# Gated attention and expert block: residual matmuls of the first batch issued behind the scores, warming matmuls spread out, copies reordered

## Chip, cores and metric

The kernel runs on one core of a Trainium2 chip. The metric is the device time in microseconds of one execution, from launch to end; the median of a few runs is compared.

## The reference, cut to what matters

```python
# x: (4, 256, 256), ctx: (4, 256, 64); four batches of 256 tokens
def xattn(h, adj_raw, Wq, Wk, gamma_raw):
    Q, K = h @ Wq.T, h @ Wk.T                       # four heads of 16, summed over heads
    sim = Q K^T / (sqrt(16) * 4)                    # (b, 256, 256)
    threshold = top_k(sim, 76)[..., -1:]            # the 76th largest of each row
    A = sigmoid(sim) * (sim >= threshold)
    A = (A + A.swapaxes(-1, -2)) * 0.5
    gamma = sigmoid(gamma_raw)
    return (1 - gamma) * adj_raw + gamma * A        # adj_raw is the layer-normed x

x = x + tanh(g_xattn) * xattn(ctx, layernorm(x), Wq, Wk, gamma_raw)
y = layernorm(x)
# 8 experts of width 176, the best 2 of a softmax over y @ gate_w.T, renormalised,
# and one shared expert of width 704, scaled by sigmoid(y @ shared_gate_w)
x = x + tanh(g_ffn) * (moe(y) + shared(y) * shared_gate(y))
```

## The kernel before, in words

Each batch of 256 tokens is two tiles (r = 0, 1) of 128 rows. Every engine has its own program, and semaphores tie them together; the order on each engine is written out by hand.

**Attention part of a batch.** TensorE makes queries and keys in one product (`query_key`), then the two tiles of scores (`similarity`, L313). VectorE finds the 76th largest of each row with ten rounds of a maximum of eight (L685) and a replacement (L689), `topk_rounds`. ScalarE makes the tanh of the scores (`tanh_sim`). VectorE then makes the adjacency `adj` (L697): tanh where the score is at or above the threshold. The new x, x2, is a residual base (x scaled and shifted, made by ScalarE in `residual_base`, L554) plus `adj` plus its transpose. For the first batch TensorE adds all three in PSUM: `first_x2` multiplies the base by the identity (L325), `adj` by the identity (`straight`, L328) and the transposed tiles (`turned`, L332/L328). The line numbers of the profile stand beside the code below.

**From x2 to y.** VectorE takes mean and variance (`first_stats`), GpSimd raises the variance to -1/2 (`first_rstd2`, L929; for later batches `rstd2`, L933 and L935), VectorE makes y (L727, L732; later L762), TensorE transposes it (L346, L351; later L365).

**Feed-forward part.** All products are fp32 split into a high and a low part of the reduced-precision type: weights `w_hi` (ScalarE, `weights_hi`, L517) and `w_lo` (GpSimd, `weights_lo`, L941), y and the hidden layer alike (`hidden_hi`, L607; `hidden_lo`, L947). A batch has nine slots m = 0 to 8 of up to two chunks of 128 hidden columns; slot s = 9g + m belongs to batch g. In slot s TensorE does `gate_up(s)` (L417), then `down(s - 2)` (L448, L450, L456). ScalarE does silu, VectorE multiplies (`hidden`), and from slot 3 on also by the combine weights `c_sb` (L821), which are spread over the partitions by a DMA, `spread_c`. The attention part of batch g + 1 is worked in among the slots of batch g: rounds of the search on VectorE in slots 0 to 5, x2, statistics and y in slot 7, the transposes of y in slot 8 behind `gate_up`.

**Weights.** `PIECES` are 13 pieces (0 to 12) of 1024 columns (the last has 512), loaded into a ring of five (`raw`) by SP's queue. Load n waits for `wlo_done` of piece n - 5, and `spread_c(0)` stands in the queue between piece 11 and piece 12. The first `EARLY` = 7 pieces are split ahead of the slots: GpSimd makes `w_lo` of `QUIET` = 5 of them, then the two powers of `first_rstd2`, waits for y, and makes the other two. Piece `EARLY` + m is split in slot m of the first batch, on GpSimd behind `hidden_lo(m)`. `gate_up` and `down` of the first batch wait for the pieces they use: `gate_up(8)` uses piece 12, `gate_up(7)` piece 10, `down(2)` piece 6.

**Warming.** `keep_warm(n)` issues n bf16 matmuls of 512 columns of zeros (L481) into a bank that is free. They stand at the start (7), behind the first query and key product (3), behind the search's seventh-from-last step (7, `WARM_TOPK`), behind x2 (4) and between the transposes of y (1).

In the early part ScalarE does: tanh of the first scores, `w_hi` piece 1, the six copies of queries and keys of batches 1 to 3 (L521, L524), `w_hi` piece 2, residual base, then the copies of the scores between further pieces.

Of the kernel before, what the change touches and what calls it, by code (L numbers as in the profile page):

```python
# [33 lines left out]
P = 128  # L34
NB, NTOK, D, DC = 4, 256, 256, 64
# [8 lines left out]
ROUNDS = (TOPK + 7) // 8  # L44
# [17 lines left out]
CONST = C_GW + KD * CW  # L62
WCOLS = PIECE * (len(PIECES) - 1) + 512
RING = 5
EARLY = 7
QUIET = 5


WARM_LOAD, WARM_COPY, WARM_TOPK, WARM_STATS, WARM_Y = 7, 3, 7, 4, 1


def place(kind, chunk):
# [31 lines left out]
def build(nc, x, qk_in, const, wpack, out):  # L104
# [4 lines left out]
    with ExitStack() as ctx:  # L109
        def sb(name, shape, dt=F32):  # L110
            return ctx.enter_context(nc.sbuf_tensor(name, shape, dt))

        def sem(name):
            return ctx.enter_context(nc.semaphore(name))

        def bank(name):
            return ctx.enter_context(nc.psum_tensor(name, [P, 512], F32))


        gate_ps = [bank("gate0"), bank("gate1")]  # L120
        up_ps = [bank("up0"), bank("up1")]
        sim_ps = bank("sim_ps")
# [12 lines left out]
        ident = const_sb[:, 0:P]  # L135
# [4 lines left out]
        idle = sb("idle", [P, 512], mybir.dt.bfloat16)  # L140
# [13 lines left out]
        base0 = sb("base0", [P, 2, D])  # L154
# [28 lines left out]
        qk0_in, ctx_in, const_in = (sem(n) for n in ("qk0_in", "ctx_in", "const_in"))  # L183
# [9 lines left out]
        tscal_done, q_copied, sim_copied, tanh_done, th1_done, base_done = (sem(n) for n in (  # L193
            "tscal_done", "q_copied", "sim_copied", "tanh_done", "th1_done", "base_done"))
# [3 lines left out]
        zeroed, xstat_step, mv1_done, topk_step, adj_done, x2a_done, x2_done = (sem(n) for n in (  # L198
            "zeroed", "xstat_step", "mv1_done", "topk_step", "adj_done", "x2a_done", "x2_done"))
        stat2_step, mv2_done, y_done, ylo_done, route_step, dz_done, comb_done = (sem(n) for n in (  # L200
            "stat2_step", "mv2_done", "y_done", "ylo_done", "route_step", "dz_done", "comb_done"))
        t2_done, hid_done, shared_added, out_done, k_copied, shared_done = (sem(n) for n in (
            "t2_done", "hid_done", "shared_added", "out_done", "k_copied", "shared_done"))
        first_rows_done = sem("first_rows_done")
        lg_copied, tail_lo_done = sem("lg_copied"), sem("tail_lo_done")
        x2_ready, x2_copied, var_ready = sem("x2_ready"), sem("x2_copied"), sem("var_ready")
# [6 lines left out]
        def later_sim_bank(b):  # L213
            return {1: sim_ps, 2: down_ps[0], 3: up_ps[1]}[b]

        def sim_bank(b, r):

            if b == 0:
                return (misc_ps, down_ps[1])[r][:, 0:NTOK]
            return later_sim_bank(b)[:, r * NTOK:(r + 1) * NTOK]  # L220
# [4 lines left out]

        def x2_of_first(r):

            return (gate_ps, up_ps)[r][1][:, 0:D]

        def yT_of_first(r, k):  # L230

# [16 lines left out]
        def qk_bank(b):  # L248
            return (up_ps[1], gate_ps[0], gate_ps[1], up_ps[0])[b]
# [51 lines left out]
        def _(pe):  # L301
            def query_key(b, ps):

                pe.matmul(ps[:, 0:NTOK], w_qk, ctxT[:, b * NTOK:(b + 1) * NTOK],
                          start=True, stop=True).then_inc(qk_ready, 1)

            def similarity(b):

                pe.wait_ge(q_copied, b + 1)
                pe.wait_ge(k_copied, b + 1)  # L310
                for r in range(2):
                    i = 2 * b + r
                    pe.matmul(sim_bank(b, r), qT[:, i * P:(i + 1) * P], kT[:, b * NTOK:(b + 1) * NTOK],  # L313
                              start=True, stop=True).then_inc(sim_ready, 1)

            def first_x2():

                pe.wait_ge(topk_step, 4 * (ROUNDS - 1) - 2)
                pe.wait_ge(const_in, 16)
                pe.wait_ge(base_done, 2)  # L320
                pe.wait_ge(q_copied, 3)
                pe.wait_ge(k_copied, 3)
                pe.wait_ge(sim_copied, NB - 1)
                for r in range(2):
                    pe.matmul(x2_of_first(r), ident, base0[:, r, :], start=True, stop=False, skip_group_check=True)  # L325

                def turned(c, r):
                    return pe.matmul(x2_of_first(r)[:, c * P:(c + 1) * P], adj[:, c, r * P:(r + 1) * P], ident,  # L328
                                     start=False, stop=(c == 1), skip_group_check=True)

                def straight(r):
                    return pe.matmul(x2_of_first(r), ident, adj[:, r, :], start=False, stop=False, skip_group_check=True)  # L332

                pe.wait_ge(adj_done, 1)
                straight(0)
                turned(0, 0)
                pe.wait_ge(adj_done, 2)
                turned(1, 0).then_inc(x2_ready, 1)
                turned(0, 1)
                straight(1)  # L340
                turned(1, 1).then_inc(x2_ready, 1)
# [134 lines left out]
                        last = high_times_both(1, r)  # L476
                last.then_inc(down_done, 1)

            def keep_warm(n):
                for _ in range(n):  # L480
                    pe.matmul(gate_ps[0][:, :], idle[:, 0:P], idle[:, :], start=True, stop=True)  # L481

            pe.wait_ge(zeroed, 1)
            keep_warm(WARM_LOAD)
            pe.wait_ge(qk0_in, 16)
            query_key(0, qk_bank(0))
            keep_warm(WARM_COPY)
            similarity(0)
            pe.wait_ge(ctx_in, 16)
            for b in range(1, NB):  # L490
                query_key(b, qk_bank(b))
            for b in range(1, NB):
                similarity(b)
            pe.wait_ge(topk_step, 4 * (ROUNDS - 4))
            keep_warm(WARM_TOPK)
            first_x2()
            keep_warm(WARM_STATS)
            first_transpose_y()
# [14 lines left out]
        def _(act):  # L513
            def weights_hi(n):
                w = min(PIECE, WCOLS - n * PIECE)
                act.wait_ge(raw_in[n % RING], 16 * (n // RING + 1))
                act.activation(w_hi[:, n * PIECE:n * PIECE + w], raw[:, n % RING, 0:w], ACT.Copy).then_inc(whi_done, 1)  # L517

            def copy_q(b):
                act.wait_ge(qk_ready, b + 1)  # L520
                act.activation(qT[:, b * NTOK:(b + 1) * NTOK], qk_bank(b)[0:DC, 0:NTOK], ACT.Copy).then_inc(q_copied, 1)  # L521

            def copy_k(b):
                act.activation(kT[:, b * NTOK:(b + 1) * NTOK], qk_bank(b)[DC:2 * DC, 0:NTOK], ACT.Copy).then_inc(k_copied, 1)  # L524

            def copy_sim(b):
                act.wait_ge(sim_ready, 2 * b + 2)
                act.activation(sim[:, b - 1, :, :], later_sim_bank(b)[:, :], ACT.Copy).then_inc(sim_copied, 1)

            def tanh_sim(b):  # L530

                if b == 0:
                    for r in range(2):
                        act.wait_ge(topk_step, 3 + r)
                        act.activation(th1[:, r, :], sim_bank(0, r), ACT.Tanh, scale=1.0 / 32).then_inc(tanh_done, 1)
                    act.wait_ge(tanh_done, 2)
                    act.wait_ge(coef_step, 4)
                    act.activation(th1[:, :, :], th1[:, :, :], ACT.Identity, bias=c_adj, scale=c_adj).then_inc(th1_done, 1)
                    return
                act.wait_ge(sim_copied, b)  # L540
                if b >= 2:
                    act.wait_ge(x2a_done, b - 1)
                act.activation(th_ps[:, :], sim[:, b - 1, :, :], ACT.Tanh, scale=1.0 / 32).then_inc(tanh_done, 1)
                act.wait_ge(tanh_done, b + 2)
                act.activation(th_ps[:, :], th_ps[:, :], ACT.Identity, bias=c_adj, scale=c_adj).then_inc(th1_done, 1)
# [69 lines left out]
            copy_q(0)  # L615
            weights_hi(0)
            tanh_sim(0)
            for n in range(1, EARLY):
                weights_hi(n)
                if n == 1:  # L620
                    for b in range(1, NB):
                        copy_q(b)
                        copy_k(b)
                if n == 2:
                    residual_base(0)
                if 2 <= n <= NB:
                    copy_sim(n - 1)
            first_split_y()
            tanh_sim(1)
            for s in range(NSLOT):  # L630
# [6 lines left out]
                silu(s)  # L637
                if g == 0 and EARLY + m < len(PIECES):
                    weights_hi(EARLY + m)
                if m == 6 and g + 1 < NB:  # L640
# [268 lines left out]
        def _(pool):  # L909
# [54 lines left out]
            pool.tensor_tensor(gw[:, :, CW:2 * CW], gw_in, gw[:, :, 0:CW].bitcast(F32), ALU.subtract).then_inc(gw_split, 1)  # L964
            for n in range(EARLY):
                if n == QUIET:
                    first_rstd2()
# [3 lines left out]
            for s in range(NSLOT):  # L971
# [3 lines left out]
                hidden_lo(s)  # L975
                if g == 0 and EARLY + m < len(PIECES):
                    weights_lo(EARLY + m)
                if m == 1 and g >= 1 and g + 1 < NB:
# [61 lines left out]
```

## Time and profile before

| what | us |
|---|---|
| median of 3 runs | 176.95 |
| lowest, highest | 176.14, 177.49 |
| the profiled execution's own time | 177.56 |
| its span, first to last instruction | 175.8 |
| TensorE busy | 168.8 (96%) |
| VectorE busy | 132.7 (75%) |
| GpSimd busy | 84.6 (48%) |
| ScalarE busy | 75.3 (43%) |

The profile is one execution. Its times run from the first instruction. A row of a timeline has start and length, engine, line, operation, output and inputs, and how many instructions are merged in it; in brackets stands the idle time ahead of it and what ended that. An fp32 product appears as several records. The granted clock of TensorE is given as a share of full speed (2.4 GHz); 0.50 is 1.2 GHz. Before the first change of clock in the trace the share shown is 1.00.

### The profile page before, as it was taken

The page shows a single profiled execution, that of the slowest core. Times are in us where ns is not written, and L with a number is a line of the kernel's source. Part 1 is how long each engine was busy: PE and PEld are TensorE (multiplying, and loading weights), DVE is VectorE, ACT ScalarE, POOL GpSimd, SP SyncE. Part 2 cuts the span into 40 slices and gives each one's busy share as a digit, 9 for nine tenths or more (in the row PEclk, how much of TensorE's full clock was granted, in tenths as well). Part 3 has the DMA queues.
Part 4 walks back from the last instruction along what each step waited for, and adds up shares of the span by engine and source line. Part 5 has one row for each costly group of instructions (what it writes and reads, how often), then busy time and mean ns, then how long its engine had stood idle before and what let it go on. Part 6 is the DMA issues. An engine that isn't in the chain of part 4 may idle for free.

```text
span 175.8 us, 3615 instructions
## 1 busy us (share of the span) xinstructions
PE 168.8 (96%) x1322; PEld 158.2 (90%) x1322; DVE 132.7 (75%) x439; ACT 75.3 (43%) x140; POOL 84.6 (48%) x92
## 2 busy tenths in 40 slices
PE   7689989999999999999999999999999999999993
PEld 2257558999999999999999999999999999999993
DVE  0799959999998797999979797999777712433451
ACT  3579815775454443432261734322423244223330
POOL 2598929799989242532234405522352124133231
PEclk9955599999999999999999999999999999999999
DMA  4998651612000000011000000210000002010001
GB/s 136 303 402 309 176 194 23 219 23 70 0 2 6 2 0 4 10 20 60 4 0 2 4 0 0 30 44 20 0 6 0 0 4 29 5 62 0 0 0 60
DMA packets 4881, 9.77 MB, mean 56 GB/s; under 512 B 480, under 2 KB 3120, under 8 KB 4864
## 3 DMA queue, kind: packets, MB, share of 16 engines
q1 hardware_dynamic: 4816, 9.47, 18.2%
q8 instruction: 10, 0.16, 0.4%
q0 software_dynamic: 48, 0.08, 0.1%
q14 instruction: 7, 0.06, 0.1%
HBM read 7.98 MB, written 1.05 MB: 51 GB/s over the span
## 4 chain that ended last, share of the span: by engine, by line
PE 90%; DMA 4%; SPq 1%; ACT 1%; DVE 1%; issue 0%; DVEq 0%
PE gate L417 27%; PE up L417 25%; PE down L448 8%; PE down L450 8%; PE down L456 8%; DMA raw<-wpack 4%; PE gate L481 2%; PE sim_ps L313 1%; PE misc L382 1%; PE up L313 1%; PE down L313 1%; PE misc L380 1%; PE misc L365 1%; PE misc L357 1%; PE sim_ps L450 1%; PE sim_ps L456 1%
## 5 line engine op out<-in xcount | busy, mean ns | idle before, releaser
L947 POOL TENSOR_TENSOR h_lo<-h,h_hi 128x512 fp32r<-128x512 f32 (+1 forms) x36 | 42.0, 1168 | 74.8 <-ACT h_hi L607 71.7
L607 ACT ACTIVATE h_hi<-h 128x512 fp32r<-128x512 f32 (+1 forms) x32 | 19.3, 605 | 40.6 <-DVE h L825 34.2
L417 PE MATMUL gate<-yT_hi,w_hi 128*128 128x256 f32 x136 | 35.9, 287 | 0.2
L417 PE MATMUL gate<-yT_hi,w_lo 128*128 128x256 f32 x136 | 34.6, 278 | 0.0
L417 PE MATMUL up<-yT_hi,w_hi 128*128 128x256 f32 x128 | 32.3, 277 | 0.0
L417 PE MATMUL up<-yT_hi,w_lo 128*128 128x256 f32 x128 | 32.3, 276 | 0.0
L448 PE MATMUL down<-w_hi,h_hi 128*128 128x256 f32 x125 | 31.8, 283 | 0.0
L450 PE MATMUL down<-w_lo,h_hi 128*128 128x256 f32 x125 | 31.6, 281 | 0.0
L941 POOL TENSOR_TENSOR w_lo<-raw,w_hi 128x1024 fp32r<-128x1024 f32 (+1 forms) x13 | 29.8, 2298 | 1.7 <-ACT w_hi L517 0.9
L417 PE MATMUL gate<-yT_lo,w_hi 128*128 128x256 f32 x136 | 26.7, 277 | 0.0
L821 DVE TENSOR_TENSOR h<-gate,c_sb 128x512 f32<-128x512 f32 (+1 forms) x24 | 15.4, 641 | 14.8 <-ACT gate L589 14.7
L685 DVE MAX8 top<-work 128x8 f32<-128x256 f32 x70 | 26.1, 414 | 0.2
L417 PEld LDWEIGHTS gate<-yT_hi,w_hi 128*128 128x128 f32 x136 | 25.6, 188 | 0.6 <-issue 0.5
L689 DVE MATCH_REPLACE8 work<-top,work 128x256 f32<-128x256 f32 x64 | 25.7, 409 | 0.0
L417 PEld LDWEIGHTS gate<-yT_hi,w_lo 128*128 128x128 f32 x136 | 25.6, 188 | 0.0
L417 PE MATMUL up<-yT_lo,w_hi 128*128 128x256 f32 x128 | 25.3, 278 | 0.0
L417 PEld LDWEIGHTS up<-yT_hi,w_lo 128*128 128x128 f32 x128 | 24.1, 188 | 0.0
L417 PEld LDWEIGHTS up<-yT_hi,w_hi 128*128 128x128 f32 x128 | 24.0, 188 | 0.0
L589 ACT ACTIVATE gate<-gate 128x512 f32<-128x512 f32 (+1 forms) x24 | 13.1, 546 | 25.3 <-PE up L417 25.2
L450 PEld LDWEIGHTS down<-w_lo,h_hi 128*128 128x128 f32 x125 | 23.5, 188 | 0.0
L448 PEld LDWEIGHTS down<-w_hi,h_hi 128*128 128x128 f32 x125 | 23.5, 188 | 0.0
L417 PEld LDWEIGHTS gate<-yT_lo,w_hi 128*128 128x128 f32 x136 | 20.6, 188 | 0.0
(154 smaller groups left out, 272.7 us busy)
## 6 DMA issues: line engine op xcount, KB each, us to landing
raw<-wpack SPq DMA_DIRECT2D x12, 512.0 KB, 4.4
xs<-x SPq DMA_DIRECT2D x4, 256.0 KB, 8.0
out<-xs SPq DMA_DIRECT2D x8, 128.0 KB, 1.8
c_sb<-cT SPq DMA_DIRECT2D x4, 128.0 KB
raw<-wpack SPq DMA_DIRECT2D x1, 256.0 KB, 3.9
qk_sb<-qk_in SPq DMA_DIRECT2D x1, 192.0 KB, 6.7
qk_sb<-qk_in SPq DMA_DIRECT2D x1, 96.0 KB, 2.5
const_sb<-const POOLq DMA_DIRECT2D x1, 80.0 KB, 3.5
```

Of the source, the lines that this page charges most:

```text
L313: pe.matmul(sim_bank(b, r), qT[:, i * P:(i + 1) * P], kT[:, b * NTOK:(b + 1) * NTOK], start=True, stop=True).then_inc(sim_ready, 1)
L417: last = pe.matmul(banks[half][s % 2][:, q * NTOK:(q + 1) * NTOK], w[:, wk], y_part[:, g, k * NTOK:(k + 1) * NTOK], start=(y_part is yT_hi ...
L448: pe.matmul(rows_of_sum(r), h_hi[:, s % 3, rows(q, r)], w_hi[:, at:at + D], start=m in (0, C_SLOT) and q == 0 and new_bank, stop=False, sk ...
L450: return pe.matmul(rows_of_sum(r), h_hi[:, s % 3, rows(q, r)], w_lo[:, at:at + D], start=False, stop=chunks[q] == CHUNKS, skip_group_check ...
L456: return pe.matmul(rows_of_sum(r), h_lo[:, s % 3, rows(q, r)], w_hi[:, at:at + D], start=False, stop=m == SLOTS - 1, skip_group_check=True)
L589: act.activation(gate_ps[s % 2][:, 0:cols], gate_ps[s % 2][:, 0:cols], ACT.Silu).then_inc(silu_done, 1)
L607: act.activation(h_hi[:, s % 3, 0:cols], h32[:, s % 2, 0:cols], ACT.Copy).then_inc(hhi_done, 1)
L685: dve.max(top8[:, r, :], source(k, r)).then_inc(topk_step, 1)
L689: dve.match_replace(work[:, r, :], top8[:, r, :], source(k, r), -BIG).then_inc(topk_step, 1)
L821: dve.tensor_tensor(h, gate_ps[s % 2][:, 0:cols].rearrange("p (q n) -> p q n", n=NTOK), c_sb[:, g % 2, None, :].to_broadcast([P, cols // N ...
L941: pool.tensor_tensor(w_lo[:, cols], raw[:, n % RING, 0:w], w_hi[:, cols].bitcast(F32), ALU.subtract).then_inc(wlo_done, 1)
L947: pool.tensor_tensor(h_lo[:, s % 3, 0:cols], h32[:, s % 2, 0:cols], h_hi[:, s % 3, 0:cols].bitcast(F32), ALU.subtract).then_inc(hlo_done, 1)
```

## The change

`first_x2` is cut in two: the products of the residual base with the identity stand in `first_base`, issued behind the scores of all batches; their banks change from `gate_ps[1]` and `up_ps[1]` to `gate_ps[1]` and `sim_ps`. The one block of seven warming matmuls becomes 8 behind the first scores, 2 behind each later query/key product, 2 behind each later pair of scores, and 2 at each of four half rounds of the search; 6 instead of 4 stand behind x2. ScalarE copies queries and keys ahead of `w_hi` piece 1. `EARLY` goes from 7 to 6, `QUIET` from 5 to 4. ScalarE's tanh of the second batch, which writes `sim_ps`, waits for x2 to be copied.

```diff
-EARLY = 7
-QUIET = 5
-WARM_LOAD, WARM_COPY, WARM_TOPK, WARM_STATS, WARM_Y = 7, 3, 7, 4, 1
+EARLY = 6
+QUIET = 4
+WARM_LOAD, WARM_COPY, WARM_CTX, WARM_QK, WARM_SIM, WARM_ROUND, WARM_STATS, WARM_Y = 7, 3, 8, 2, 2, 2, 6, 1
@@ x2_of_first
-            return (gate_ps, up_ps)[r][1][:, 0:D]
+            return (gate_ps[1], sim_ps)[r][:, 0:D]
@@ TensorE
-            def first_x2():
-                pe.wait_ge(topk_step, 4 * (ROUNDS - 1) - 2)
+            def first_base():
                 pe.wait_ge(const_in, 16)
                 pe.wait_ge(base_done, 2)
-                pe.wait_ge(q_copied, 3)
-                pe.wait_ge(k_copied, 3)
+                pe.wait_ge(sim_copied, 1)
+                for r in range(2):
+                    pe.matmul(x2_of_first(r), ident, base0[:, r, :], start=True, stop=False, skip_group_check=True)
+
+            def first_x2():
                 pe.wait_ge(sim_copied, NB - 1)
-                for r in range(2):
-                    pe.matmul(x2_of_first(r), ident, base0[:, r, :], start=True, stop=False, skip_group_check=True)
...
-            def keep_warm(n):
+            def keep_warm(n, ps=gate_ps[0]):
                 for _ in range(n):
-                    pe.matmul(gate_ps[0][:, :], idle[:, 0:P], idle[:, :], start=True, stop=True)
+                    pe.matmul(ps[:, :], idle[:, 0:P], idle[:, :], start=True, stop=True)
...
             similarity(0)
+            keep_warm(WARM_CTX, up_ps[1])
             pe.wait_ge(ctx_in, 16)
             for b in range(1, NB):
                 query_key(b, qk_bank(b))
+                keep_warm(WARM_QK, up_ps[1])
             for b in range(1, NB):
                 similarity(b)
-            pe.wait_ge(topk_step, 4 * (ROUNDS - 4))
-            keep_warm(WARM_TOPK)
+                keep_warm(WARM_SIM)
+            first_base()
+            for half_round in range(2 * (ROUNDS - 3), 2 * (ROUNDS - 1)):
+                pe.wait_ge(topk_step, 2 * half_round)
+                keep_warm(WARM_ROUND)
             first_x2()
@@ ScalarE
+                if b == 1:
+                    act.wait_ge(x2_copied, 2)
...
             tanh_sim(0)
+            for b in range(1, NB):
+                copy_q(b)
+                copy_k(b)
             for n in range(1, EARLY):
                 weights_hi(n)
                 if n == 1:
-                    for b in range(1, NB):
-                        copy_q(b)
-                        copy_k(b)
-                if n == 2:
                     residual_base(0)
-                if 2 <= n <= NB:
-                    copy_sim(n - 1)
+                if n < NB:
+                    copy_sim(n)
```

## Rows read from the trace of the kernel before

**Rows 1.** The page: busy tenths in forty slices, clock in tenths.
```profile
DVE  0799959999998797999979797999777712433451
...
PEclk9955599999999999999999999999999999999999
```
**Rows 2.** Waits of TensorE, 24 us to the end: total, times, longest.
```profile
PE misc L346 <- DVE y L727: 0.5, 1, 0.5
```
**Rows 3.** Timeline of VectorE: start us, length us, what, idle before.
```profile
21.25 0.48 DVE L697 SCALAR_TENSOR_TENSOR adj<-down,top,th 128x256 f32<-128x256 f32 x1
23.47 0.43 DVE L719 BATCH_NORM_STATS2 st<-gate 128x6 f32<-128x256 f32 x1 [1.74 <-PE gate L328]
```
**Rows 4.** Timeline of TensorE in the first batch.
```profile
5.37 0.82 PE L481 MATMUL gate<-idle 128*128 128x512 bf16 x3
...
9.23 2.07 PE L304 MATMUL gate<-qk_sb 64*128 64x256 f32 x4 [1.99 <-DMA qk_sb<-qk_in]
...
17.79 3.17 PE L481 MATMUL gate<-idle 128*128 128x512 bf16 x7
20.75 1.06 PE L325 MATMUL gate<-base,const_sb 128*128 128x256 f32 x2
...
23.27 0.39 PE L328 MATMUL up<-const_sb,adj 128*128 128x128 f32 x2
...
25.70 0.44 PE L346 MATMUL misc<-const_sb,y 128*128 128x128 f32 x2 [0.52 <-DVE y L727]
```
**Rows 5.** Windows of 1 us: length, TensorE busy (count), clock, DMA share, GB/s.
```profile
8.00:9.00 1.00, 0.00 (x0) 0.83 1.06 365
...
22.00:23.00 1.00, 1.00 (x6) 0.84 0.75 303
```
**Rows 6.** Timeline of ScalarE in the first batch.
```profile
10.53 1.06 ACT L517 ACTIVATE w_hi<-raw 128x1024 fp32r<-128x1024 f32 x1 [0.76 <-DMA raw<-wpack]
...
13.49 0.38 ACT L524 ACTIVATE kT<-up 64x256 f32<-64x256 f32 x1
```
**Rows 7.** The page, groups: busy, mean ns, idle before and its releaser.
```profile
L941 POOL TENSOR_TENSOR w_lo<-raw,w_hi 128x1024 fp32r<-128x1024 f32 (+1 forms) x13 | 29.8, 2298 | 1.7 <-ACT w_hi L517 0.9
```
**Rows 8.** Timeline of GpSimd.
```profile
24.39 0.57 POOL L929 TENSOR_TENSOR rs<-rs,const_sb 128x1 f32<-128x1 f32 x1 [2.26 <-DVE rs L723]
...
34.39 1.30 POOL L947 TENSOR_TENSOR h_lo<-h,h_hi 128x512 fp32r<-128x512 f32 x1 [0.71 <-ACT h_hi L607]
...
49.33 1.30 POOL L947 TENSOR_TENSOR h_lo<-h,h_hi 128x512 fp32r<-128x512 f32 x1 [0.55 <-ACT h_hi L607]
...
57.18 0.22 POOL L933 TENSOR_SCALAR rs<-mv 128x2 f32<-128x2 f32 x1 [0.39 <-DVE mv L659]
57.48 0.71 POOL L935 TENSOR_TENSOR rs<-rs,const_sb 128x2 f32<-128x2 f32 x1
```
**Rows 9.** Timeline of VectorE, later in the first batch's slots.
```profile
42.97 0.69 DVE L821 TENSOR_TENSOR h<-gate,c_sb 128x512 f32<-128x512 f32 x1
...
58.24 0.73 DVE L762 TENSOR_SCALAR y<-xs,mv,rs 128x256 f32<-128x256 f32 x2
```
**Rows 10.** Timeline of TensorE at the end of slot 8.
```profile
60.04 0.60 PE L365 MATMUL misc<-const_sb,y 128*128 128x128 f32 x4
60.40 0.36 PE L448 MATMUL down<-w_hi,h_hi 128*128 128x256 f32 x1
```
**Rows 11.** SP's queue, issues; last, two windows: length, clock, DMA share, GB/s.
```profile
36.63 0.76 SPq L275 DMA_DIRECT2D c_sb<-cT  x1
38.08 0.34 SPq L286 DMA_DIRECT2D raw<-wpack  x1
...
72.58 0.65 SPq L275 DMA_DIRECT2D c_sb<-cT  x1
...
41.00:41.50 0.50, 1.00 0.34 131
...
76.00:76.50 0.50, 1.00 0.43 47
```

More of the change, by code:

```diff
@@ L314, in similarity @@
                               start=True, stop=True).then_inc(sim_ready, 1)
-            def first_x2():
-                pe.wait_ge(topk_step, 4 * (ROUNDS - 1) - 2)
+            def first_base():
                 pe.wait_ge(const_in, 16)
                 pe.wait_ge(base_done, 2)
-                pe.wait_ge(q_copied, 3)
-                pe.wait_ge(k_copied, 3)
-                pe.wait_ge(sim_copied, NB - 1)
+                pe.wait_ge(sim_copied, 1)
                 for r in range(2):
                     pe.matmul(x2_of_first(r), ident, base0[:, r, :], start=True, stop=False, skip_group_check=True)
+            def first_x2():
+                pe.wait_ge(sim_copied, NB - 1)
                 def turned(c, r):
```

## The prediction

> **What bounds the kernel now.** I read the page first [rows 1]: VectorE is busy from the second slice on, and TensorE's granted clock is at half for most of the slices from 9 to 22 us. Then the waits of TensorE from 24 us to the end [rows 2]: the reader is to see that one wait of 0.5 us is all there is. From the transposes of the first batch at 25.70 us on TensorE is never without work, so the end moves by what the start of the feed-forward part moves, plus every new hole in TensorE's stream.
>
> Ahead of 25.70 us two timelines matter. VectorE's search of the first batch runs without a hole and its last adjacency tile ends at 21.25 + 0.48 = 21.73 us; its next instruction, the statistics, starts only at 23.47 us, 1.74 us later, for the product in `gate` [rows 3]. TensorE in that time is still at old business: seven warming matmuls from 17.79 us, then the residual products from 20.75 us, and all this at half clock, the turned tile coming last [rows 4]. The clock windows show a fall within 8 to 9 us (mean 0.83, so at about 8.7), after TensorE had stopped 1.99 us ahead of 9.23, at 7.2 us, and the return within 22 to 23 us (mean 0.84) [rows 5]. At half clock (1.2 GHz) a warming matmul costs 3.17/7 = 0.45 us; at full clock (2.4 GHz) three took 0.82 us, with the fixed end taken off 0.21 each; a 256-column fp32 product of 0.9 at half clock (2.07 for two, less the end) is taken as 0.45 or a little less at full clock [rows 4].
>
> **The change, part by part.**
> Residual products early. The two leave the path behind `adj_done`. In their place stand, at full clock, `turned(1,0)` behind the second adjacency tile: start 21.75, a turned product is there 0.39 us after its start [rows 4], so 22.14 us, and the statistics begin at 22.17 instead of 23.47: 1.30 us earlier. The second tile needs three more products, 0.23 + 0.43 + 0.39, after the first's 0.23: from 21.75 that is 23.03 us, when VectorE comes free of the first statistics (0.84 us after 22.17), so the 1.30 us hold for both tiles. If the clock is at half there, `turned(1,0)` takes twice as long and most of it is still gained at the first tile, little at the second (0.4 us); ends of this term: 0.4 and 1.3, taken 1.3.
>
> Warming matmuls. 8 after the first scores fill 7.2 to 8.9 us; 2 after each of three query/key products and each of three scores; 2 at each of four points of the search; 6 instead of 4 behind x2. In full clock TensorE's list is: query/key from 9.23 us, three of 0.45 and six fillers of 0.21, done at 11.9 us; scores, six products of 0.43 and six fillers, done at about 15.8; residual products, two of 0.43, about 16.7 us. The four points of the search lie in its eighth and ninth of ten rounds, after 17 us, so nothing is late. The six behind x2 end at 22.9 + 1.3 = 24.2 us, just ahead of y at 24.4 (25.70 less 1.30). Cost nothing at full clock; their cover is the search on VectorE.
>
> Copies ahead of the second piece. ScalarE now does them in a row as the products come (six of 0.38 us, last input at 11.6 us): done 12.4 us against 13.87 [rows 6]. The second `w_hi` goes from 10.53 to about 12.4, so GpSimd's second piece can start at 13.5 us. A `w_lo` piece costs GpSimd 2.37 us (mean 2.30 with the short one) [rows 7], so with three of them from there, four pieces end at about 20.9 us (a wait or two for `w_hi` included), ahead of the first tile's power at 24.39 - 1.30 = 23.1 us [rows 8]. Free. The new wait of ScalarE (`x2_copied` ahead of the second batch's tanh) is for its own instruction just before; behind it stand only its own later ones: nothing. No DMA is issued elsewhere in program order.
>
> One piece later on GpSimd. `EARLY` 7 to 6 and `QUIET` 5 to 4 keep two pieces behind y as before, but push every later piece by one slot: one more 2.37 us in the slots, and the short last one (half as long, 1.3) goes from slot 5 to slot 6. From `hidden_lo(4)` (49.33 us before) GpSimd's order is now hidden_lo 1.25, piece 2.37, hidden_lo 1.25, piece 2.37, hidden_lo 1.25, last piece 1.31: 9.8 us without a hole. Before, it was free 0.39 us ahead of 57.18 and waited for the statistics of the second batch: `rs` at 57.18, its power done 57.48 + 0.71 = 58.19, y at 58.24 and ready at 58.97 [rows 8, 9]. TensorE took y at 60.04 and went on to the down products at 60.40 [rows 10], so there was 1.1 us of slack. Now `hidden_lo(4)` at 48.03, last piece done 57.83, power 58.84, second y tile 59.63, two of its transposes 0.18 more: down products at about 59.85 us. That is 0.55 earlier than 60.40, not 1.30: 0.75 us is given back, whatever the first term was. (The products of slot 8 also wait for the last piece: 57.83 against 57.35, inside the same 0.75.)
>
> The combine weights. SP's queue sends piece 11, then `c_sb`, then piece 12. Piece 11 needs GpSimd's piece 6, which was one of the two right behind y and is now made behind `hidden_lo(0)`: 34.39 - 1.30 = 33.09, plus 1.25 and 2.37, 36.7 us. So `c_sb`, which left at 36.63 [rows 11], leaves 0.34 behind it at about 37.1, 1.7 us later in the shifted plan, with 512 KB just ahead of it. VectorE wants it at 42.97 - 1.30 = 41.67 us [rows 9]. Bounds: alone in the second batch its bytes flow until about 76.6, 4.0 us behind its issue at 72.58 [rows 11]: 41.1, no wait; with the 512 KB served first (1.4 us at the 365 GB/s of [rows 5]), 42.5: 0.9 us. I take 0.4, since the first batch's own transfer shared the engines with the 256 KB issued at 38.08, and both were in by about 41.5, 4.9 behind its issue [rows 11]: 42.0. VectorE has no hole until slot 6, so `hidden_lo(4)` and with it GpSimd's chain of 9.8 us move by the same 0.4.
> In the Trainium skill, "DMA: Bandwidth & Descriptors", section "Issuing engines are not separate DMA queues", transfers run on the same 16 engines and interleave whichever engine started them; by that the wait is between the two bounds, and the overlap shown is its only support here.
>
> Sum against the profiled execution (span 175.8, time 177.56 us): -1.30 + 0.75 + 0.40 = -0.15 us, 177.4. That execution lies 0.6 us above the median of 176.95, so for the median: 176.8 us. Own range of this case, from the bounds of `c_sb`: 176.4 to 177.3.
>
> **The rivals.**
> Gain kept. If GpSimd's chain or `c_sb` does not decide (the chain of 9.8 us is only just longer than the 1.1 us of slack allows), all 1.3 us stay: 175.65 us. For it: GpSimd's share is only 48%; against it: the chain is in program order and has no hole.
>
> Clock falls again (the slower side). The decisive stretch is about 19.7 to 20.9 us, where TensorE has nothing between the last filler and the first adjacency tile, behind a search in which each half round has only 0.43 us of fillers. In the trace the fall came some 1.4 us into a hole [rows 5], and the 64-row fp32 products from 9.23 on, though back to back, did not bring the clock back. If the fall comes before x2's products are done, the second tile is ready at 23.6 and the six fillers take 6 x 0.43 = 2.6 us: TensorE comes to y at about 26.1 us, 0.4 behind 25.70, instead of 1.3 ahead, and with 0.75 and 0.4 on top the time is 178.3 to 178.6. It decides from a fall ahead of about 23 us. A fall as early as the scores would queue everything (over a dozen half-clock fillers of 0.43 and six scores of 0.9 behind the fall): up to 181 us. For it: low activity of those products; against it: bf16 fillers now lie in every stretch.
> The Trainium skill, "TensorE: Matmul & The Clock Gate", Part 1, holds that the half clock is the default and activity releases it; by that the filled search keeps full clock and the first term is 1.3.
>
> More than expected. If other executions of the kernel before return to full clock later than 22.3 us, they lose 0.5 us for each us, which the new one would not: 1.3 kept and 0.6 of this: 175.0 us.
>
> The change does not do what it says (residual products still late): they wait for `base_done`, about 14.5 us, and the first copied scores, 15.1 us. Both are there by 15.8; I give it nothing beyond the clock's case.
>
> **How the numbers follow.** Forecast 0.45, gain kept 0.22, clock 0.21 (of which 0.05 the early fall), more than expected 0.12. About 1% (1.8 us) is what a measurement can tell from no change. Faster by over 1% (below 175.2): 0.12. Slower by over 1% (above 178.7): the early fall and part of the other, 0.13. Within: 0.75. The range leaves out the early fall and the fastest case's far half: 175.2 to 178.6 us.
>
> **What would show it.** Statistics of the first tile at about 22.2 us; a clock row of 1.00 from 9 to 25 us; y of the second batch and the power on GpSimd close behind the last `w_lo`, with a hole in TensorE ahead of slot 8 and ahead of the transposes; `h<-gate,c_sb` of the first batch with a wait ahead of it. The forecast is wrong if TensorE has no wait between 50 and 60 us, or if the clock row shows 0.5 behind 20 us.

## The result, and the profile after

The changed kernel is slower. Median 177.68 us of 13 runs (177.18 to 178.45) against 176.66 us of 13 runs of the kernel before; the ratio is 1.0053, interval 1.0034 to 1.0071, or +0.9 us. The forecast was -0.15 us. The range held the time, the sign was wrong. The profiled execution has a span of 176.7 us against 175.8, so the pair of traces shows the same +0.9 us, and it can be followed step by step. Both profiled executions lie above their kernel's median (177.56 us by 0.9, 178.45 by 0.8), for different reasons, and it is partly luck that this pair differs by what the medians differ. Of some later kernels a few executions fell into a slower state, up to 188.5 us; medians and ratios below leave them out.

First the granted clock, in windows of 1 us (length, TensorE busy and count, clock, DMA share, GB/s), kernel after, where [rows 5] had 0.83 and 0.84:

```profile
8.00:9.00 1.00, 1.00 (x6) 1.00 1.07 388
...
22.00:23.00 1.00, 1.00 (x9) 1.00 0.65 160
```

The clock did not fall: the fillers confirm it, eight in 1.90 us from 7.77 us on, 0.24 each, where half clock takes 0.45. The early part on TensorE and VectorE, timelines of the kernel after:

```profile
5.42 1.35 PE L482 MATMUL gate<-idle 128*128 128x512 bf16 x3
6.71 0.70 PE L313 MATMUL misc<-kT,qT 64*128 64x256 f32 x2
...
7.77 1.90 PE L482 MATMUL up<-idle 128*128 128x512 bf16 x8
...
18.64 1.89 PE L482 MATMUL gate<-idle 128*128 128x512 bf16 x8
21.61 0.67 PE L333 MATMUL gate<-adj,const_sb 128*128 128x256 f32 x2 [1.08 <-DVE adj L704]
```

```profile
21.84 0.48 DVE L704 SCALAR_TENSOR_TENSOR adj<-down,top,th 128x256 f32<-128x256 f32 x1
22.90 0.43 DVE L726 BATCH_NORM_STATS2 st<-gate 128x6 f32<-128x256 f32 x1 [0.58 <-PE gate L329]
```

The statistics stand 0.58 us behind the last adjacency tile instead of 1.74 [rows 3]: 1.16 us gained. But the whole search is 0.59 us later (21.84 against 21.25). The three fillers ahead of the first scores took 1.35 us instead of the 0.82 of [rows 4], so here the clock was at half level for most of them. That code is the same in both kernels. At the statistics 0.57 us of gain is left in this pair of executions.

Then the slots. VectorE and SP's queue, kernel after; the last fence is its chain that ended last, as start, length, what:

```profile
43.05 0.69 DVE L828 TENSOR_TENSOR h<-gate,c_sb 128x512 f32<-128x512 f32 x1 [0.67 <-DMA c_sb<-cT]
...
60.29 0.74 DVE L769 TENSOR_SCALAR y<-xs,mv,rs 128x256 f32<-128x256 f32 x2 [1.82 <-POOL rs L942]
```

```profile
35.14 2.38 POOL w_lo L948
37.52 0.02 issue
37.54 0.33 SPq L286
37.87 0.04 issue
37.91 5.01 DMA c_sb<-cT
```

This is the step of the combine weights as forecast: piece 6's `w_lo` ends at 37.5, piece 11 is issued, `c_sb` leaves at 37.91 and takes 5.01 us, and VectorE waits 0.67 us for it. Its product starts at 43.05 against 42.97 [rows 9]: the 0.57 us are gone. GpSimd and TensorE at the end of the slots, kernel after:

```profile
49.41 1.30 POOL L954 TENSOR_TENSOR h_lo<-h,h_hi 128x512 fp32r<-128x512 f32 x1 [0.55 <-ACT h_hi L615]
...
57.89 1.27 POOL L948 TENSOR_TENSOR w_lo<-raw,w_hi 128x512 fp32r<-128x512 f32 x1
59.24 0.22 POOL L940 TENSOR_SCALAR rs<-mv 128x2 f32<-128x2 f32 x1
```

```profile
59.30 0.36 PE L418 MATMUL gate<-yT_hi,w_hi 128*128 128x256 f32 x1 [0.87 <-POOL w_lo L948]
...
60.76 0.76 PE L366 MATMUL misc<-const_sb,y 128*128 128x128 f32 x4
61.30 0.36 PE L449 MATMUL down<-w_hi,h_hi 128*128 128x256 f32 x1
```

`rs` starts 9.83 us behind `hidden_lo(4)`, as worked out (9.8), and at 59.24 instead of 57.18 [rows 8]. TensorE has a hole of 0.87 us ahead of slot 8, and the down products behind the transposes start at 61.30 instead of 60.40 [rows 10]: +0.90 us, the whole difference of the spans. The page's chain (engines on the chain of work that ended last) names it too; in the kernel before TensorE had 90% of it and VectorE 1%:

```profile
PE 70%; DVE 15%; POOL 8%; DMA 3%; issue 1%; ACT 1%; DVEq 0%; SPq 0%
```

### The profile page after: what moved, and what is told of

It is laid out like the page before. It is cut to its first block, busy times and chain, and to the rows that moved or that the text cites. A ratio compares the mean times of both kernels' runs of the same rounds, so it can differ in the third digit from the quotient of the medians.

```text
span 176.7 us, 3661 instructions
## 1 busy us (share of the span) xinstructions
PE 170.4 (96%) x1345; PEld 156.4 (89%) x1345; DVE 132.8 (75%) x439; ACT 75.4 (43%) x140; POOL 84.7 (48%) x92
## 4 chain that ended last, share of the span: by engine, by line
PE 70%; DVE 15%; POOL 8%; DMA 3%; issue 1%; ACT 1%; DVEq 0%; SPq 0%
PE gate L418 21%; PE up L418 19%; PE down L449 7%; PE down L451 7%; PE down L457 6%; DVE work L696 5%; POOL w_lo L948 5%; DVE top L692 4%; POOL h_lo L954 3%; DMA c_sb<-cT 3%; PE gate L482 3%; PE misc L366 1%; DVE h L832 1%; DVE h L828 1%; PE misc L383 1%
```

## The experiments

Theory A: the early part gains, and the slots give back more, by `c_sb` and by GpSimd's chain. Each experiment was timed against the kernel before in the same job (medians there 176.69 to 176.78 us). A ratio is not exactly the quotient of two medians, so both are given.

| kernel | median us | ratio to before, interval |
|---|---|---|
| changed kernel | 177.68 | 1.0053 [1.0034, 1.0071] |
| a1 split shift alone | 178.20 | 1.0083 [1.0053, 1.0114] |
| a2 early part only | 176.28 | 0.9969 [0.9940, 0.9998] |
| a3 changed, `c_sb` first | 177.10 | 1.0018 [0.9990, 1.0046] |
| a4 three pieces behind y | 179.86 | 1.0163 [1.0116, 1.0211] |
| b1 residual early alone | 176.59 | 0.9986 [0.9965, 1.0008] |
| b2 warming alone | 176.30 | 0.9965 [0.9940, 0.9989] |
| b3 split shift, `c_sb` first | 177.69 | 1.0048 [1.0027, 1.0069] |
| b4 copies ahead, EARLY 7, QUIET 5 | 176.74 | 0.9986 [0.9966, 1.0007] |
| c1 early part, 1 filler at the copy | 177.29 | 1.0015 [0.9985, 1.0046] |
| c2 early part, 5 fillers at the start | 177.21 | 1.0013 [0.9984, 1.0043] |
| c3 a3, `rs` ahead of the last piece | 177.87 | 1.0057 [1.0025, 1.0089] |

**a1, the kernel before with the split moved.**

```diff
-EARLY = 7
-QUIET = 5
+EARLY = 6
+QUIET = 4
```

> The kernel before with EARLY = 6 and QUIET = 4 alone. Theory A (the time goes in the slots: w_lo piece 6 is made behind hidden_lo(0), so c_sb leaves SP's queue late, and the last piece stands ahead of rs of the second batch): piece 6 ends at about 38.0 us, c_sb issues at 38.3 and lands 5 us later at about 43.3, 0.4 to 0.5 behind the 42.93 at which VectorE wants it; hidden_lo(4) at about 49.8; rs 9.8 us behind it; down products of slot 8 at 61.5 to 61.7 instead of 60.40. 1.1 to 1.3 us slower than the kernel before: 177.8. Theory B (the time is lost in the early part, by the start of the search or the fillers): within 0.3 us of the kernel before.

Measured +0.83%, 1.5 us. Waits of TensorE, then VectorE, run a1:

```profile
PE gate L417 <- POOL w_lo L941: 1.0, 1, 1.0
```

```profile
22.43 0.43 DVE L719 BATCH_NORM_STATS2 st<-gate 128x6 f32<-128x256 f32 x1 [1.25 <-PE gate L328]
...
42.44 0.69 DVE L821 TENSOR_TENSOR h<-gate,c_sb 128x512 f32<-128x512 f32 x1 [0.52 <-DMA c_sb<-cT]
```

Both waits appear without the other half of the change, so theory B is out: the loss is in the slots, and by the middle of its interval it is larger than the net. The first row matters for something else: this early part is that of the kernel before, and yet the statistics wait 1.25 us here, not 1.74.

**a2, the changed kernel with EARLY = 7, QUIET = 5 and ScalarE's old order.**

```diff
-EARLY = 6
-QUIET = 4
+EARLY = 7
+QUIET = 5
@@ ScalarE: copies of queries and keys back behind weights_hi(1), base behind weights_hi(2)
```

> The changed kernel with EARLY = 7, QUIET = 5 and ScalarE's order as in the kernel before: what is left is the residual products behind the scores and the spread warming matmuls. Theory A: the gain of the early part stands alone, 0.6 to 1.3 us faster than the kernel before (175.4 to 176.0), the statistics of the first tile 0.5 us behind the last adjacency tile instead of 1.74, and no wait of TensorE in slot 8. Theory B: no faster than the kernel before.

Measured -0.31%, 0.55 us (0.04 to 1.06 by the interval): just below the expected 0.6 to 1.3, the sign right. Timeline of VectorE, run a2:

```profile
22.29 0.43 DVE L727 BATCH_NORM_STATS2 st<-gate 128x6 f32<-128x256 f32 x1 [0.58 <-PE gate L329]
...
41.80 0.69 DVE L829 TENSOR_TENSOR h<-gate,c_sb 128x512 f32<-128x512 f32 x1
```

In this pair of executions the statistics are 1.18 us earlier than in [rows 3] and the span is 1.2 us shorter (174.6 against 175.8), with no wait for `c_sb` and none of TensorE's behind it. Over all executions it is 0.55. The execution of the kernel before that was profiled is not typical; b1 to b3 and the section on the prediction show why.

**a3, the changed kernel with `c_sb` ahead of piece 11.**

```diff
-                if n == len(PIECES) - 1:
+                if n == len(PIECES) - 2:
                     spread_c(0)
```

> The changed kernel with the DMA of c_sb ahead of piece 11 in SP's queue instead of behind it. Theory A: c_sb leaves at about 36.1 us and lands ahead of 41.9, VectorE's wait of 0.67 us ahead of h<-gate,c_sb is gone, hidden_lo(4) and rs come 0.6 us earlier; 0.6 us faster than the changed kernel: 177.1. Theory C (hidden_lo(4) is bound by GpSimd's own chain, c_sb covers only slack): the wait is gone and the time is within 0.2 us of the changed kernel.

Ratio 1.0018 against 1.0053: 0.6 us less, as theory A had it, and the medians, 177.10 against 177.68, say the same. The two come from two jobs and their intervals overlap, so the size rests on the trace too. VectorE and GpSimd, run a3:

```profile
42.30 0.69 DVE L828 TENSOR_TENSOR h<-gate,c_sb 128x512 f32<-128x512 f32 x1
```

```profile
48.66 1.29 POOL L954 TENSOR_TENSOR h_lo<-h,h_hi 128x512 fp32r<-128x512 f32 x1 [0.56 <-ACT h_hi L615]
...
58.51 0.22 POOL L940 TENSOR_SCALAR rs<-mv 128x2 f32<-128x2 f32 x1
```

No wait is left ahead of 42.30, `hidden_lo(4)` is 0.75 us earlier than in the changed kernel (0.10 of it from an earlier search), and `rs` still comes 9.85 us behind it. Theory C falls by the trace: GpSimd's chain did not have slack ahead of `hidden_lo(4)`, it moved with `c_sb`.

**a4, the changed kernel with EARLY = 7 and QUIET = 4.**

> The changed kernel with EARLY = 7 and QUIET = 4: three w_lo pieces are made behind y, so pieces 7 to 12 go back to their slots, piece 6 is ready at about 33.2 us, and c_sb is not behind a late piece. Theory A: both terms given back are gone, rs of the second batch at about 57 us again, no wait of TensorE in slot 8; 0.5 us or more faster than the kernel before (176.2 or less), 1.5 faster than the changed one. Rival: VectorE's small subtraction for dz, which took 0.9 us and ended with GpSimd's second piece, now waits for the third (up to 2.4 us more), and hidden_lo(0) is 1.7 us later; then TensorE waits in slot 2 or in down(0), and the kernel is no faster than the changed one.

The rival held: +1.6%, 2.9 us. GpSimd, then VectorE, run a4:

```profile
25.91 7.10 POOL L948 TENSOR_TENSOR w_lo<-raw,w_hi 128x1024 fp32r<-128x1024 f32 x3 [0.85 <-DVE y L739]
```

```profile
29.76 0.91 DVE L791 TENSOR_TENSOR dz<-lmax 128x2 f32<-128x2 f32 x1
30.70 2.33 DVE L793 COPY dz<-lg 128x2 f32<-128x2 f32 x1
```

The subtraction got in between the second and third piece (its end, 30.67, is 4.76 us behind 25.91, two pieces); the copy of two numbers behind it then lasted 2.33 us and ended at 33.03, with the third piece (33.01). The slots' waits are gone as forecast, but TensorE waits 2.2 us ahead of slot 2, a place that the rival named; what it waits for there the trace does not name. The profiled execution is the fastest of the six, so not all of the 2.9 us is followed here.

**b1, residual products early and nothing else; b2, warming spread and nothing else.** Both on the kernel before.

```diff
@@ b1, TensorE (banks gate_ps[1] and sim_ps)
             for b in range(1, NB):
                 similarity(b)
+            first_base()
             pe.wait_ge(topk_step, 4 * (ROUNDS - 4))
             keep_warm(7)
@@ b2, TensorE (residual products stay in first_x2)
             similarity(0)
+            keep_warm(8, up_ps[1])
...
+                keep_warm(2, up_ps[1])     # behind each query/key product
...
+                keep_warm(2)               # behind each pair of scores
-            pe.wait_ge(topk_step, 4 * (ROUNDS - 4))
-            keep_warm(WARM_TOPK)
+            for half_round in range(2 * (ROUNDS - 3), 2 * (ROUNDS - 1)):
+                pe.wait_ge(topk_step, 2 * half_round)
+                keep_warm(2)
...                                        # six instead of four behind x2
```

> The kernel before with the residual products behind the scores (banks gate_ps[1] and sim_ps), the warming matmuls as before. Theory A (two causes kept the residual products on the path, their place and the half clock; taking either away is enough for most): TensorE falls to half clock as in the kernel before, the products behind the adjacency run at half clock unless it has returned, statistics 0.7 to 1.1 us behind the last adjacency tile; 0.2 to 0.5 us faster than the kernel before. Rival: the clock alone carries the gain, and this one is within 0.1 us of the kernel before.

> The kernel before with the warming matmuls spread as in the changed kernel, the residual products where they were. At full clock the two residual products take 0.9 us from the end of the last filler at about 19.9, so they are done at 20.8, about when the first adjacency tile is there. Theory A: granted clock 1.00 throughout, statistics 0.6 us behind the last adjacency tile, 0.4 to 0.6 us faster than the kernel before, the same as residual and warming together (176.4). Rival: the place of the products carries the gain, and this one is no faster than the kernel before.

b2 gives all of the gain (0.9965; a2 had 0.9969), b1 at most a part (0.9986, its interval holds 1). The intervals of the two overlap, so that b1 gains less than b2 is likely, not shown. TensorE, then VectorE, run b2:

```profile
20.30 0.59 PE L325 MATMUL up<-base,const_sb 128*128 128x256 f32 x2
21.05 0.70 PE L332 MATMUL gate<-adj,const_sb 128*128 128x256 f32 x2 [0.16 <-DVE adj L701]
```

```profile
22.43 0.43 DVE L723 BATCH_NORM_STATS2 st<-gate 128x6 f32<-128x256 f32 x1 [0.58 <-PE gate L328]
```

At full clock the late residual products are done at 20.9 us, ahead of the adjacency: their place costs nothing, and the statistics stand 0.58 us behind the adjacency again. What had put them on the path was the half clock. In b1 the clock fell within 9 to 10 us, as in the kernel before, and yet the statistics wait no longer. Windows and VectorE, run b1:

```profile
9.00:10.00 1.00, 1.00 (x5) 0.68 1.06 413
```

```profile
22.61 0.43 DVE L723 BATCH_NORM_STATS2 st<-gate 128x6 f32<-128x256 f32 x1 [0.58 <-PE gate L329]
```

Either change takes the residual products off the path. In b1 the clock was back within 19 to 20 us, ahead of the adjacency. b1 adds no warming, so what it gains should hang on when the clock comes back in an execution; that is argued, as there is one trace of b1.

**b3, a1 with `c_sb` ahead of piece 11.**

> The kernel before with EARLY = 6, QUIET = 4 and the DMA of c_sb ahead of piece 11. Theory A: what c_sb cost is gone (0.5 to 0.6 us of the 1.4 us that EARLY = 6 and QUIET = 4 cost), the chain of GpSimd stays: rs of the second batch 9.8 us behind hidden_lo(4), down products of slot 8 about 0.75 to 0.85 us later than in the kernel before; 177.4 to 177.7. Theory C (c_sb explains it all): as fast as the kernel before.

1.0048 against 1.0083: `c_sb` is 0.6 us and the chain of GpSimd 0.85 us (0.5 to 1.2 by the interval; that of the difference holds 0, so the 0.6 leans on a3 and on the waits in the traces). Both terms are there without the early part's change. Its trace, TensorE and VectorE, shows the early part of the kernel before in yet another execution:

```profile
6.82 1.22 PE L313 MATMUL misc<-kT,qT 64*128 64x256 f32 x2
...
21.55 0.59 PE L325 MATMUL up<-base,const_sb 128*128 128x256 f32 x2
```

```profile
23.96 0.43 DVE L719 BATCH_NORM_STATS2 st<-gate 128x6 f32<-128x256 f32 x1 [0.58 <-PE gate L328]
```

Here the clock was at half for the first scores (1.22 us a product), so the search came late, and was back at full for the residual products (0.59 us), so that the statistics wait only 0.58 us. Nothing is won by that: they start at 23.96, 0.49 us later than in [rows 3], and the execution is the slowest of its twelve. The same code of the early part thus gives a wait of 1.74 us [rows 3], 1.25 (a1) or 0.58 (b3), depending on when the clock comes back.

**b4, the changed kernel with EARLY = 7 and QUIET = 5.**

> The changed kernel with EARLY = 7 and QUIET = 5 (ScalarE's copies still ahead of the second piece): five w_lo pieces must be done ahead of the first power, the second of them starts at about 14.4 us, so the fifth ends at about 24.1 us, 0.3 to 0.9 us behind the 23.2 to 23.8 at which the variance is there. Theory A: the first power waits for GpSimd's own piece, y and the feed-forward part come 0.3 to 0.9 us later than in the run with the early part only; slots as in the kernel before, no wait of TensorE in slot 8; 176.7 to 177.2. Rival: the wait is hidden, and it is as fast as the early part only, 176.4.

GpSimd, run b4:

```profile
16.41 7.00 POOL L948 TENSOR_TENSOR w_lo<-raw,w_hi 128x1024 fp32r<-128x1024 f32 x3 [0.18 <-ACT w_hi L523]
23.36 0.58 POOL L936 TENSOR_TENSOR rs<-rs,const_sb 128x1 f32<-128x1 f32 x1
```

The first power stands right behind the fifth piece, as expected, but it is only 0.15 us late: in a2, with its statistics at the same time, it starts at 23.21. That is less than expected. 176.74 us is inside the expected range, but a2 had 176.28 and the intervals overlap: whether the copies ahead of the piece cost anything by themselves stays open. They gain nothing that shows. b4 is the changed kernel without the split shift, and 0.9 us faster than it by the medians, 1.2 by the ratios.

**c1 and c2, fewer fillers in the early part of a2** (one instead of three between the first product and the first scores; five instead of seven at the start).

> The early part only (EARLY = 7, QUIET = 5, ScalarE's order as before) with one warming matmul instead of three between the first query/key product and the first scores. At half clock three take 1.3 us against 0.8 us for the copies, so they delay the first scores by 0.6 us; one takes 0.45 us and never does. Theory D (the spread between executions comes from whether the clock returns ahead of these three): first scores at about 6.1 us whatever the clock, spread of the times smaller, median 0.1 to 0.4 us below 176.4. Rival: with fewer fillers the clock returns later, the first scores themselves run at half clock (0.5 us each more) and the median is the same or higher.

> The early part only, with five warming matmuls instead of seven at the start. The seven at half clock end at 4.28 us and the first query/key product starts right behind them without a wait, while its input was issued at 0.72 us and needs 2.5 us by the page, so it is there at about 3.3. Theory D: the product starts at about 3.5 us, the search and all behind it 0.6 to 0.8 us earlier; 175.6 to 175.9. Rival: the clock returns later, the product, fillers and scores run at half clock and up to 0.8 us is lost again; 176.2 to 176.6.

The rivals held, and c2 went past its rival's 176.2 to 176.6: 177.3 and 177.2 us, 0.8 to 1.0 above a2 (another job, and the intervals touch), with single runs from 175.7 to 178.2. For c1 the profiled execution (span 174.5) is one of the short ones, so its trace does not show where the others lose; that it is the clock is argued from c2, whose profiled execution is the slowest of its twelve. TensorE, run c2:

```profile
3.42 1.22 PE L304 MATMUL up<-qk_sb 64*128 64x256 f32 x2
...
7.96 3.60 PE L482 MATMUL up<-idle 128*128 128x512 bf16 x8
...
21.35 1.89 PE L482 MATMUL gate<-idle 128*128 128x512 bf16 x8
23.07 0.59 PE L333 MATMUL gate<-adj,const_sb 128*128 128x256 f32 x2
```

The first product does start at 3.42 instead of 4.27, but products and fillers then run at half clock until past 12 us; eight fillers take 3.60 us, and TensorE's list reaches the adjacency at 23.07, 2 us later than in a2 (21.00) and 1.4 us after the first tile was there (21.66). It is the pile-up that the prediction gave as "a fall as early as the scores would queue everything", in another kernel and from another start: here the clock did not fall, it came back late.

**c3, a3 with the power of the second batch ahead of the last piece on GpSimd.**

```diff
+                if s == 6:
+                    rstd2(1)            # instead of in slot 7, behind weights_lo(12)
                 if g == 0 and EARLY + m < len(PIECES):
                     weights_lo(EARLY + m)
```

> The changed kernel with c_sb ahead of piece 11, and on GpSimd the power of the second batch ahead of the last w_lo piece instead of behind it. Theory A (both ends of GpSimd's chain bind TensorE: y for the transposes, the last piece for the products of slot 8): y is ready 1.3 us earlier, but the products of slot 8 wait until the last piece is done at about 59.5 us and the transposes follow at 60.9; 0.3 to 0.6 us slower than the run with c_sb ahead (177.7 to 178.0). Rival (only y binds): 0.7 us faster than it, 176.6.

177.87 us, inside theory A's 177.7 to 178.0 and 0.8 above a3's 177.10, where 0.3 to 0.6 were expected. TensorE and VectorE, run c3:

```profile
58.75 0.36 PE L418 MATMUL gate<-yT_hi,w_hi 128*128 128x256 f32 x1 [1.50 <-POOL w_lo L948]
...
60.61 0.36 PE L449 MATMUL down<-w_hi,h_hi 128*128 128x256 f32 x1
```

```profile
57.41 1.67 DVE L769 TENSOR_SCALAR y<-xs,mv,rs 128x256 f32<-128x256 f32 x2 [0.42 <-POOL rs L942]
```

TensorE's wait for the last piece grows from 0.4 (a3) to 1.50 us. How much each end binds can be read too. With y ready early, the down products start 1.86 us behind the start of slot 8 (58.75 to 60.61); in the changed kernel it is 2.00 us (59.30 to 61.30). So waiting for y costs 0.14 us there, and the rest of the loss is the hole for the last piece. Neither order of the two on GpSimd saves it.

## Why the prediction was wrong, point by point

**The first term was mis-sized: 1.30 forecast, 0.55 measured (a2), with the interval 0.04 to 1.06.** Its mechanism was right, and on the execution profiled before even its size: a2's trace is 1.18 us ahead of [rows 3]. The step that failed is the last one of the sum, where the difference worked out against the execution of 177.56 us was carried unchanged to the median. That execution was one in which the clock came back at 22.3 us, when the residual products had all but ended. The row was read as what the kernel costs, but it was what one return of the clock costs. With the same code the wait is 1.25 us in a1, and 1.25 less the hand-over of 0.58 leaves 0.67 us to gain, near the 0.55 measured. The mean granted clock of a whole execution tells roughly which kind it was: 0.961 for the profiled one, 0.971 for a1's. Of the 91 executions of the kernel before that were timed beside the experiments, 25 have 0.961 (mean time 177.0 us), 55 have 0.97 to 0.98 (176.6) 10 have 1.00 (178.0), as b3's trace has, and one has 0.933. The kind that was profiled is a minority, and 0.5 us slower than the common one. With a lowest run of 176.14 and the profiled one at 177.56, the spread hinted at it. The rival "more than expected" had the sign of this effect reversed: it assumed other executions to return later than the profiled one. Were the term 0.55 in the forecast's sum, it would have said +0.6 us, the right sign.

**The hand-over behind the adjacency was 0.58 us, not 0.44**, in after, a2, a3, b1, b2 and b3 alike. The first turned product was taken as starting at once behind the second tile. A small miss, 0.14. TensorE's list ran late as well, and that cost nothing: the residual products ended at 18.80 us where the plan had 16.7, still far ahead of the adjacency at 21.61.

**The chain of GpSimd: 0.75 forecast, 0.85 measured (b3).** The size was right, and so were the 9.8 us from `hidden_lo(4)` to `rs` (9.83) and the hole ahead of slot 8. Which end decides was not: the plan had y decide the whole 0.75, with the last piece inside of it, but the last piece decides, and y adds 0.14 (c3).

**The combine weights: 0.40 forecast (0 to 0.9), 0.6 measured** (a1 against b3, the changed kernel against a3; 0.67 us of wait in the trace). The place, SP's queue behind piece 11, was right. The size was low by three small pieces: it left at 37.91, where the plan has 37.1 plus 0.75 (the slots are that much later than with the assumed 1.30 us), took 5.01 us instead of 4.9, and the product started another 0.13 behind. The Trainium skill's rule ("DMA: Bandwidth & Descriptors", "Issuing engines are not separate DMA queues") holds that transfers share the 16 engines and interleave; the trace agrees, as the landing at 42.92 lies between the two bounds, 41.9 and 43.3 when moved by the 0.8 us that the issue was late.

**The clock rival did not happen**: 1.00 throughout in the profile. The hole of 1.08 us ahead of the adjacency and the mixture of 64-row products and fillers were harmless. No run shows its price: c2 has the same pile-up and its slowest run is 178.2 us, where the prediction had up to 181.

**Sum.** Measured terms: -0.55 (a2) + 0.85 (b3) + 0.6 (a1 less b3) = +0.9 us, and +0.94 was measured. The last two are a1's +1.46 cut in two, so this is a2 and a1 added up. Each has an interval of half a microsecond to either side, so the close agreement is more than the runs can promise; what carries the cause is that each wait stands in the traces and comes and goes with its own edit. The cost of the copies' order by itself stays open. The versions without the split shift, a2 and b2, are faster than the changed kernel and, by intervals that just leave out 1, than the kernel before: 176.28 and 176.30 us.

## What to carry to other kernels

When one row carries a term of the sum, ask in how many executions it has that length, and size the term by the spread of the runs where a clock or a landing sits in it. A knob such as "prepare one piece less ahead" moves every later piece, its DMA, and each small transfer queued behind that DMA; write out the helper engine's order to the end of the stage and compare it with each deadline. Before moving work off a path, check whether it is on the path for its place or for the clock it runs at.

## What the hardware showed that was not expected

Some of VectorE's instructions on SBUF operands lasted as long as GpSimd worked on a `w_lo` piece: 0.91 us for a subtraction and 2.33 us for a copy of 128x2 numbers in a4, each ending with a piece; in c3 two y tiles took 1.67 us (0.73 in [rows 9]) beside the last piece of 1.26 us. Maxima and replacements in the same stretch kept their 0.4 us. In the Trainium skill, "SBUF — State Buffer", section "Who interferes with whom", VectorE in its two-port mode and GpSimd contend for one shared port pair, which the first to issue holds for the whole instruction. The row of the copy in a4 agrees, as it waits for one whole piece of 2.37 us; no row shows in which mode the copy ran.

The granted clock is shown as 1.00 until its first change in a trace: in c2 the windows show 1.00 from the start, while eight fillers take 3.60 us, 0.45 each, which is half clock. There the length of a filler is the better reading. And the moment of the clock's return moves from execution to execution: the three fillers ahead of the first scores, the same code in all, took 0.82 us (a2), 1.06 (b1) or 1.35 (after), and this alone shifts the search by up to 0.6 us.
